# New orders of work at both ends and inside each slot of a gated cross-attention kernel

### What is the reference?

```python
x = x + tanh(g_xattn[0]) * xattn(layernorm(x), ctx, ctx, Wq, Wk, Wv, Wo, bo, mask)
x = x + tanh(g_ffn[0]) * ffn(layernorm(x), W_fc, b_fc, A_fc, B_fc, W_proj, b_proj, A_proj, B_proj)
# xattn: q = x@Wq, k = ctx@Wk, v = ctx@Wv; softmax(q k^T / 8, masked, causal) @ v @ Wo + bo
# ffn:   lin1 -> gelu (exact) -> lin2
# lin:   y = x @ fake_quant(W)^T + b + 2 * (x @ A^T) @ B^T
```

### What does the change do?

In the loop, the jobs run in the order query-key 0 to 3, value 0, value 1, where value 0 stood third; DVE copies both values at the end of a slot, after fillers and statistics. In the last slots with work of attention, DVE copies the last quarter of probT and adds y before the fourth mask step, and ACT takes one value copy. At the front, the load of the first six batches of x is split in two; ACT takes two more copies, DVE two fewer; part of two key projections runs before the low half of Wk is there; both first value projections stand before the second half of the scores of batch 0; DVE copies the first values before the mask steps, and scales Wo after slot 1. At the end, steps for the feed-forward weights, norms and statistics move by some slots, among them the third group's statistics (31 to 32) and norm (from 32 to the front of 33).

```diff
-JOBS = [("qk", 0), ("qk", 1), ("v", 0), ("qk", 2), ("qk", 3), ("v", 1)]
+JOBS = [("qk", 0), ("qk", 1), ("qk", 2), ("qk", 3), ("v", 0), ("v", 1)]
...
+            sp.dma_start(X[:, 2 * P:6 * P], x[:, 2 * P:6 * P]).then_inc(ld_x1, 16)
...
-                if b in (24, 28, 31):
-                    group_rstd((24, 28, 31).index(b))
-                if b in (26, 30, 32):
-                    group_resid((26, 30, 32).index(b))
-                if b == 24:
+                if b in (20, 26, 32):
+                    group_rstd((20, 26, 32).index(b))
+                if b in (22, 28):
+                    group_resid((22, 28).index(b))
+                if b == 26:
                     weight_1_lo()
-                if b == 29:
+                if b == 30:
...
-            act.dma_start(X[:, 0:6 * P], x[:, 0:6 * P]).then_inc(ld_x0, 16)
+            act.dma_start(X[:, 0:2 * P], x[:, 0:2 * P]).then_inc(ld_x0, 16)
...
-            def second_copy():
-                act.wait_ge(qk_done, FEATS + 1)
-                act.activation(qk[:, 1, 0], A0[:, :].rearrange("p (a t) -> p a t", a=2), ACT.Copy)\
-                    .then_inc(qk_out, 4)
+            def second_copies():
+                for j in range(2):
+                    act.wait_ge(qk_done, FEATS + j + 1)
+                    act.activation(qk[:, 1, j], A[j][:, :].rearrange("p (a t) -> p a t", a=2),
+                                   ACT.Copy).then_inc(qk_out, 2)
+
+            def last_values(i, c):
+                w = 2 * (c % 2)
+                act.wait_ge(v_done, 4 * (2 * i + c // 2) + w + 1)
+                act.activation(v[:, c // 2 % 2, w // 2, 0:512], A[LAST_JOBS.index(("v", 0))][:, :], ACT.Copy)\
+                    .then_inc(v_out, 1)
 
...
                 elif not second:
                     jobs(i, c, (0, 1))
                 if second:
-                    jobs(i, c, (3, 4))
+                    jobs(i, c, (2, 3))
+                if there(i, c) and not pair_there(i, c, 1):
+                    last_values(i, c)
                 if there(i, c):
                     exps(i, c, 2)
                 if not (first or second):
...
             def first_slot():
 
+                values_copy(0, 0, 0)
+                values_copy(0, 0, 1)
                 mask_max(0, 0, 2)
+                inverse(0, 0, 0)
                 mask_max(0, 0, 3)
-                batch_bias(0, 1)
-                inverse(0, 0, 0)
                 inverse(0, 0, 1)
-                second_copy(1)
                 second_copy(2)
                 second_copy(3)
-                values_copy(0, 0, 0)
-                values_copy(0, 0, 1)
-                inverse(0, 0, 2)
-
-            def slot(i, c, filler=None, early=None):
+                batch_bias(0, 1)
+
+            def slot(i, c, filler=None, early=None, front=None):
                 second = isinstance(i, int) and 4 * i + c == 1
                 if there(i, c - 2):
                     headT_copy(i, c - 2, 0)
                     headT_copy(i, c - 2, 1)
+                if front:
+                    front()
+                soon = not pair_there(i, c, 1)
+                if soon and there(i, c - 1):
+
+                    inverse(i, c - 1, 3)
                 if there(i, c):
                     mask_max(i, c, 0)
-
-                soon = not pair_there(i, c, 1)
-                if (second or soon) and there(i, c - 1):
-                    inverse(i, c - 1, 3)
+                if second:
+                    inverse(0, 0, 2)
                 if there(i, c):
                     mask_max(i, c, 1)
                 if there(i, c - 1):
-                    if not (second or soon):
+                    if not soon:
                         inverse(i, c - 1, 3)
                     probT_copy(i, c - 1, 1)
                 if there(i, c):
                     mask_max(i, c, 2)
+                if soon and there(i, c - 1):
+                    probT_copy(i, c - 1, 3)
+                    add_y(i, c - 2)
+                if there(i, c):
                     mask_max(i, c, 3)
                 if there(i, c + 1):
                     batch_bias(i, c + 1)
                 if there(i, c):
                     inverse(i, c, 0)
-                if there(i, c - 2) and pair_there(i, c, 1):
+                if there(i, c - 2) and not (soon and there(i, c - 1)):
                     add_y(i, c - 2)
-                if there(i, c - 1):
+                if there(i, c - 1) and not soon:
                     probT_copy(i, c - 1, 3)
-                if there(i, c - 2) and not pair_there(i, c, 1):
-                    add_y(i, c - 2)
                 if early:
                     early()
+                if soon and there(i, c):
+
+                    values_copy(i, c, 1)
                 if there(i, c):
-                    values_copy(i, c, 0)
-                    if soon:
-                        values_copy(i, c, 1)
                     inverse(i, c, 1)
                 if second:
+                    dve.wait_ge(ld_x1, 16)
                     pair_stats(0, 1)
-                    values_copy(0, 1, 1)
                 if filler:
                     filler()
-                if c % 2 == 0 and pair_there(i, c, 1):
+                if c % 2 == 0 and not soon:
                     pair_stats(i, c // 2 + 1)
+                if there(i, c) and not soon:
+                    values_copy(i, c, 0)
+                    values_copy(i, c, 1)
                 if there(i, c):
                     inverse(i, c, 2)
-                if there(i, c) and not soon and not second:
-                    values_copy(i, c, 1)
 
...
-            slot(0, 1, gate_wo)
-            dve.wait_ge(ld_x1, 16)
+            slot(0, 1)
+            gate_wo()
+            dve.wait_ge(ld_x2, 16)
...
-                if b in (18, 19, 20):
-                    quantise(0, b - 18)
-                if b in (22, 24, 26):
-                    quantise(1, (b - 22) // 2)
+                if b in (18, 20, 22):
+                    quantise(0, (b - 18) // 2)
+                if b in (24, 26, 28):
+                    quantise(1, (b - 24) // 2)
                 if b in LORA_SLOTS:
                     add_lora(LORA_SLOTS.index(b))
-                if b in (23, 27):
-                    c = (b - 23) // 4
+                if b in (19, 25, 32):
+                    c = (19, 25, 32).index(b)
                     dve.wait_ge(x_done, 4 * c + 4)
                     group_stats(c)
-                if b in (25, 29):
-                    group_norm((b - 25) // 4)
-                if b == 31:
-                    dve.wait_ge(x_done, 12)
-                    group_stats(2)
-                if b == 32:
-                    group_norm(2)
+                if b in (21, 27):
+                    group_norm((21, 27).index(b))
 
             turns = {31: lambda: turned_lo(0), 32: lambda: turned_lo(1)}
             for b in range(LAST + LEAD, BATCHES + 2):
-                slot(LOOPS, b - LAST, lambda: filler(b), turns.get(b))
+                slot(LOOPS, b - LAST, lambda: filler(b), turns.get(b),
+                     (lambda: group_norm(2)) if b == 33 else None)
             dve.wait_ge(x_done, BATCHES)
             for c in range(1, GROUPS + 1):
...
+            pe.wait_ge(w_hi, 4)
+            for j in range(4, 6):
+                first_project(Wk_hi, Wk_lo, j, 2 * P, range(2))
             pe.wait_ge(wk_lo1, 1)
             for j in range(4, 6):
-                first_project(Wk_hi, Wk_lo, j, 2 * P)
+                first_project(Wk_hi, Wk_lo, j, 2 * P, range(2, 3))
             pe.wait_ge(qk_out, 4)
-            pe.wait_ge(qk0_dve, 2)
+            pe.wait_ge(qk0_dve, 1)
             pe.wait_ge(wq_lo, 2)
             scores(0, 0, range(4))
             for j in range(6, FEATS):
                 first_project(Wk_hi, Wk_lo, j, 2 * P)
             for j in range(4, FEATS):
                 first_project(Wq_hi, Wq_lo, j, 0).then_inc(qk_done, 1)
-            pe.wait_ge(wv_lo, 1)
-            project_v(0, 0, 0, FIRST_V[0])
+            for n in range(2):
+                pe.wait_ge(wv_lo, n + 1)
+                project_v(0, 0, n, FIRST_V[n])
             pe.wait_ge(qk_out, FEATS)
-            pe.wait_ge(qk0_dve, 3)
+            pe.wait_ge(qk0_dve, 2)
             scores(0, 0, range(4, FEATS))
-            pe.wait_ge(wv_lo, 2)
-            project_v(0, 0, 1, FIRST_V[1])
             for c in range(LEAD):
                 slot(0, c)
             with pe.Fori(0, LOOPS) as i:
```

More of the change, by code:

```diff
@@ L93, in build @@
         Wt = sb("Wt", [P, 2, FF])
+        rowmin = sb("rowmin", [P, 2, HEADS])
         W1_hi = sb("W1_hi", [P, FF], F32R)
@@ L98, in build @@
         wrow = sb("wrow", [2, P])
-        rowmin = sb("rowmin", [P, 2, HEADS])
         rowsum = sb("rowsum", [P, 2, HEADS])
@@ L130, in build @@
         FIRST_BANKS = (O0, O1, T0, T1, A2, A3, O0, O1)
-        FIRST_V, CENTRED = (T0, O0), (A0, A1)
-        LORA, LORA_SLOTS = (O0[:, P:P + FF // 2], O1[:, 0:FF // 2]), (21, 28)
+        FIRST_V, CENTRED = (T0, T1), (A0, A1)
```

(32 more changed lines are left out.)

### What did one profiled run look like?

The page is one execution under the profiler, slowest core; times in us unless marked ns, Lnnn a source line. Parts: engine busy times, 40 slices in busy tenths (PEclk is TensorE's granted clock), DMA queues, the critical chain, the costliest instruction groups (busy, mean ns, idle before and its releaser), DMA issues.

```text
span 445.7 us, 13339 instructions
## 1 busy us (share of the span) xinstructions
PE 439.2 (99%) x4454; PEld 404.1 (91%) x4454; DVE 349.4 (78%) x1637; ACT 323.6 (73%) x1260; POOL 209.6 (47%) x223
## 2 busy tenths in 40 slices
PE   8999999999999999999999999999999999999997
PEld 6889999999999999999999999999999988889897
DVE  4898787888878787889788888888988899745441
ACT  5788877777777777777778887877777777744531
POOL 3575554535453545363636455356555455412420
PEclk9999999999999999999999999999999999999999
DMA  7960000000000000000000000000000000001102
GB/s 232 397 270 2 3 2 1 0 0 0 0 0 0 0 0 1 1 1 2 2 2 1 1 3 1 2 2 2 1 3 2 2 2 2 1 0 49 47 25 73
DMA packets 4659, 12.71 MB, mean 29 GB/s; under 512 B 896, under 2 KB 1536, under 8 KB 4352
## 3 DMA queue, kind: packets, MB, share of 16 engines
q1 hardware_dynamic: 4032, 10.88, 6.4%
q10 hardware_dynamic: 576, 1.18, 0.8%
HBM read 9.96 MB, written 2.10 MB: 27 GB/s over the span
## 4 chain that ended last, share of the span: by engine, by line
PE 92%; DVE 4%; DMA 1%; ACT 1%; issue 1%; POOL 0%; SPq 0%; DVEq 0%; POOLq 0%
PE A L839 14%; PE O L874 13%; PE T L854 13%; PE O L886 13%; PE A L792 11%; PE A L794 10%; PE A L793 10%; PE T L1050 6%; DVE prob L525 2%; DMA prob<-in_L_xattn_Wk 1%; PE O L1019 1%; DVE v L498 0%; DVE qk L556 0%; ACT prob L376 0%; POOL Wk_lo L286 0%
## 5 line engine op out<-in xcount | busy, mean ns | idle before, releaser
L249 POOL TENSOR_TENSOR prob<-prob,invsum 128x512 f32<-128x512 f32 x128 | 133.5, 1046 | 178.1 <-DVE invsum L533 178.1
L376 ACT ACTIVATE prob<-prob,rowmin 128x128 f32<-128x128 f32 x512 | 198.4, 396 | 0.0
L525 DVE CUSTOM_DVE_ANT_0 prob<-A,bias,rstd 128x128 f32<-128x128 f32 x512 | 144.0, 348 | 20.2 <-PE A L839 19.7
L376 ACT ACTIVATION_READ_ACCUMULATOR prob<-prob,rowmin 128x1 f32 x512 | 100.3, 196 | 0.0
L385 ACT ACTIVATE probT<-T 128x512 f32<-128x512 f32 x64 | 37.7, 589 | 80.2 <-PE T L854 80.1
L854 PE MATMUL T<-ident,prob 128*128 128x128 f32 x512 | 68.8, 276 | 0.1
L839 PE MATMUL A<-qk 64*128 64x128 f32 x1024 | 66.2, 279 | 0.6 <-issue 0.3
L874 PEld LDWEIGHTS O<-probT,v 128*64 128x64 f32 x1024 | 55.3, 137 | 12.1 <-issue 12.1
L839 PEld LDWEIGHTS A<-qk 64*128 64x128 f32 x1024 | 59.9, 188 | 6.5 <-issue 5.6
L874 PE MATMUL O<-probT,v 128*64 128x128 f32 x1024 | 63.0, 276 | 0.4 <-DVE probT L539 0.4
L886 PE MATMUL O<-Wo_sb,headT 128*128 128x128 f32 x512 | 62.9, 275 | 0.0
(11 more groups left out here) (152 smaller groups left out, 705.4 us busy)
## 6 DMA issues: line engine op xcount, KB each, us to landing
XC<-in_xc SPq DMA_DIRECT2D x1, 3072.0 KB, 20.5
out<-X SPq DMA_DIRECT2D x7, 256.0 KB, 2.0
X<-in_x SPq DMA_DIRECT2D x1, 1664.0 KB, 13.5
XC<-in_xc SPq DMA_DIRECT2D x2, 256.0 KB, 6.0
XC<-in_xc SPq DMA_DIRECT2D x1, 512.0 KB, 9.5
Wo_sb<-in_L_xattn_Wo SPq DMA_DIRECT2D x1, 512.0 KB, 10.2
maskb<-in_mask_BxS_bf SPq DMA_DIRECT2D x1, 448.0 KB, 20.3
X<-in_x ACTq DMA_DIRECT2D x1, 384.0 KB, 6.7
```

The costliest lines, as they stand in the source:

```text
L249: pool.tensor_tensor(pr, pr, invsum[:, c % 2, 4 * g:4 * g + 4].unsqueeze(2) .to_broadcast([P, 4, P]), ALU.mult).then_inc(prob_done, 1)
L376: e = act.activation(prob[:, c % 2, h, :], prob[:, c % 2, h, :], ACT.Exp, bias=rowmin[:, c % 2, h:h + 1], scale=-1.0, accum_out=rowsum[:, ...
L525: m = dve.tensor_tensor_reduce(prob[:, c % 2, h, :], A[g][:, n * P:n * P + P], bias[:, c % 2, :], rstd[:, k:k + 1], FMAX, ALU.add, ALU.min ...
```

### What were the times without the change?

| | |
|---|---|
| median of three runs | 447.93 us (447.75 to 448.79) |
| profiled execution: time, span | 447.54 us, 445.7 us |
| PE busy | 439.2 us, 99% of the span |
| DVE busy | 349.4 us, 78% |
| ACT busy | 323.6 us, 73% |
| POOL busy | 209.6 us, 47% |
| PE on the chain that ended last | 92%; DVE 4% |
| DVE busy between 20.71 and 32.17 us (slot 1) | 11.18 of 11.46 us |

### What happened to the run time?

Faster: a run takes 0.67% less time than it did.

The kernel with the change takes 445.13 us in the median of five runs (444.49 to 445.53), the kernel before beside it 447.75 us (447.52 to 448.79). The ratio is 0.9933, with a 95% interval of 0.9921 to 0.9946: 2.6 us less. The span of the profiled execution fell from 445.7 to 443.2 us, at a granted clock of 1.0 in both.

A forecast was written before the change was run, and what follows sets the result against it. PE was taken to bound the kernel, busy 439.2 of 445.7 us. Loop 0, front 1.0 and end 0.6 sum to 1.6 us gained, giving 446.3 us (0.36% faster), with a range of 445.3 to 447.8.

The forecast's parts named there:

- the loop: Slots between front and end: PE shows no wait the trace can name, so the new job order wins 0 us.
- the front: Start of the kernel up to slot 1: filled or vanished waits give 1.2 us, less 0.2, so 1.0 us.
- the end: Last slots: the probT wait of 0.4 us and the headT wait of 0.2 go, about 0.6 us.
- 0.4 for probT: At the end: probT's last quarter is copied before the fourth mask step, worth the 0.4 us wait.
- 0.2 for headT: At the end: with the third statistics later, the headT wait of 0.2 us goes.
- the strongest way to the other side: Loop: late value copies hold back next scores, 0.1 us in 28 slots, +2.8, ending at 449.1; chance of slower 0.06.
- 0.6 ahead of the first scores: Front: Wk_lo wait (0.4 us) filled with projections, first scores (0.3) behind one DVE copy, not two; together about 0.6.
- 0.3 ahead of their second half: Front: second half of the scores has a value projection before it and finds its copy done, 0.3 us.
- 0.3 for mask steps: Slot 1: two waits for mask steps, 0.3 us together, vanish because DVE no longer carries its backlog.
- less 0.2: Slot 0: a mask-step wait may come back, as value copies stand before the mask steps; 0.2 us taken off.
- DVE's backlog: Slot 1: the reason given for two mask-step waits, 0.3 us together, which vanish once DVE no longer carries it.

### Why the prediction fell short

The kernel gained 2.6 us where 1.6 were forecast (445.13 us against 446.3, just under the range that began at 445.3). TensorE bounds the kernel, as was said, and the main cause is that it loses less time at the end: 1.3 us of the 2.6, shown by the kernel before with the new end alone, which took 0.9972 of its time and 80.29 instead of 81.57 us from the scores of slot 30 to the last matmul. The second cause is the order of the jobs, 0.75 us in the traces. That the total came out within 1.2 us is in part luck: the front was forecast too high, and the end and the loop too low.

- **The end was forecast at 0.6 us and gave 1.3.** The mechanism was right, the size was not. The step that failed was to add up the listed waits (0.4 for probT, 0.2 for headT). The list leaves out stalls inside a group of matmuls and beside it, which count as busy. Read from start to start, slot 30 gave 0.52 us where 0.4 were listed, slot 31 gave 0.16 where nothing was listed, and four phases of slot 32 (turned probabilities and output projections) gave 0.62 where 0.2 were listed: there the turns of the kernel before held TensorE for 1.27 us (the listed wait included) and 1.04 us, where the kernel after has 0.87 for each. The order inside the last slots was worth 0.72 us (run alone: 80.85 us) and the feed-forward steps that were moved with it the other 0.56. The Trainium skill, page "Perfetto Trace Analysis", section "Identifying the Most-Contended Engine", says that the busy share of matmuls is not a good measure of how close a kernel is to its peak. This case agrees: the share was 99% before and after, and the span still fell by 2.5 us.
- **The loop was forecast at 0 and gave 0.75.** The step that failed was that without a listed wait there is nothing to win. With the old order, the first five spacings behind the first value job were 0.116 to 0.123 us, where the kernel after has 0.113 to 0.114, which is some 0.027 us a slot, in 28 slots. With the old order put back into the kernel after, slots 2 to 29 took 329.26 us instead of 328.43 and the kernel 445.79 us instead of 445.13. That kernel still copies both values late, so it is the order and not a copy at the same time. In time the order is less sure: the new order with the late copies, alone in the kernel before, could not be told from nothing (0.9996, from 0.9981 to 1.0011), and with the new end it gave the ratio of the end alone. Why the pace is slower is open; a value job just ahead is not the whole reason, since in some slots of two kernels with the old order the slow spacings stood elsewhere.
- **The late value copies do no harm.** That they hold back the next scores was the strongest way to the other side; no wait for them shows in the kernel after, and its slots take 11.68 us instead of 11.71.
- **The front was forecast at 1.0 us and gave 0.15 to 0.35.** The step that failed was to count each listed wait as time to win (0.6 ahead of the first scores, 0.3 ahead of their second half, 0.3 for mask steps, less 0.2). Counted from the first projection, in traces in which that began at 7.28 us or later, the scores of slot 2 begin 24.44 to 24.63 us later with the new front and 24.79 to 24.83 with the old. Nothing of this is confirmed by the times: the new front alone was timed at 0.9997 (0.9988 to 1.0007), and the kernel after with the old front at 445.57 us, with a ratio of 0.9951 (0.9934 to 0.9968) that overlaps 0.9933. All of it lies ahead of the first scores: from there to the scores of slot 2 the kernel before took 20.61 us and the kernel after 20.64. The value projection that moved ahead had stood in the time in which TensorE waits for the mask steps of batch 0. Without it, the stretch from the second half of the scores to the next scores takes 4.62 us instead of 4.72, though 0.69 us of work left it. The two waits for mask steps did not vanish: they are 0.4 us in all, one of them moved into slot 0. They were put down to DVE's backlog, but in slot 1 of the kernel after DVE stands idle for 0.89 us before its first mask step, and TensorE waits 0.18 us for a mask step all the same: it is the plain chain of scores, mask step and next job. Kernels with the new front also take 0.14 us less in slot 19, which is unexplained.
- **One part was not seen at all.** The whole diff also moves a small tile in memory by some lines, which the excerpt above leaves out; this shifts W1 and what follows by 128 bytes a partition. With that line alone, the groups of twelve feed-forward matmuls fell from about 2.88 to 2.85 us, 0.25 us in all in the trace (447.29 us, ratio 0.9992, from 0.9982 to 1.0001).

The terms of the traces are 1.3, 0.75, 0.15 to 0.35, 0.15 (slot 19) and 0.25, together 2.6 to 2.8, against 2.6 measured. The times of the parts run alone add up to less (0.9 for the end, 0.4 for the order, 0.1 for the front and 0.5 for the tile by their medians, 1.9), which their intervals of some 0.5 us either way allow for; that nothing is gained by their meeting is likely, but not shown.

### What carries over to other kernels?

Where an engine is busy for 99% of the span, compare where its phases begin, slot by slot, and not its waits: take the shortest instance of a phase as the norm and add up what the others have over it. Phases at the start are compared only between executions that began alike. When work is moved ahead, ask first what it was hiding where it stood. And read a diff's allocations too, since a tile's place alone can move the pace of matmuls.

### What was not expected of the hardware?

- The pace of matmuls depends on the order in which they run. With a job of three matmuls of 512 columns in third place, the first five spacings of the 256-column matmuls behind it were 0.116 to 0.123 us in all slots from 2 to 29 of five kernels with the old order; in the other two this holds outside the slots named next. In the kernels with the new order the spacings in that place were 0.113 to 0.114.
- The same instructions can run in two regimes within one execution. With the old order and the late copies alone, the jobs took 4.34 to 4.36 us up to slot 18, with 0.117 to 0.119 us between the matmuls of the first two jobs and 0.113 to 0.116 behind the value job, and 4.31 from slot 19 on. The new front alone shows it in slots 17 and 18. What set the regime is open.
- A shift of operands by 128 bytes a partition changed the spacing of 512-column matmuls from about 0.233 to 0.230 us.
- The start of the kernel differs from execution to execution: the first projection began between 6.80 and 7.91 us in eleven traces. The PE timelines of before and after show it: start, length, instruction, first of before,

```profile
5.09 1.88 PE L961 MATMUL A<-prob,centre 128*128 128x512 f32 x4
6.90 0.35 PE L949 MATMUL O<-tT_hi,Wq_hi 128*128 128x256 f32 x1
```

then of after.

```profile
5.22 2.54 PE L974 MATMUL A<-prob,centre 128*128 128x512 f32 x4
7.68 0.35 PE L962 MATMUL O<-tT_hi,Wq_hi 128*128 128x256 f32 x1
```

The same four matmuls took 1.88 us in one and 2.54 in the other, up to 1.06 us for one of them where the other trace has 0.59. Both pages give the granted clock as full there, but the traces' own records of the clock begin later than the program does: the first entry, at full level, stands 4.95 us behind the start of the span in before and 6.54 in after, with TensorE at work since about 1.6 us in both. Eight of the eleven traces have such a record, with its first entry between 4.74 and 7.81 us. Those of the four matmuls that began before it took 0.61 to 1.06 us, and those that began behind it 0.59 to 0.60; and the later the entry stands, the later the first projection began. So the granted clock fits as the reason, though no record tells what was granted before the first entry. It also stands late (6.23 us) with the new order alone, where nothing at the start is changed, so the 0.78 us by which the first projection of after is late are most likely chance. The Trainium skill, page "TensorE: Matmul & The Clock Gate", section "What's actually happening", says that the number of matmuls that run slowly at the start varies from run to run of one kernel; these traces, each of another kernel, fit that: none to three of the four were slow.
